# Two elementwise additions of a gated recurrent layer moved from VectorE into accumulating DMA transfers

### Which function is being tuned?

```python
xn = layernorm(x)                                   # over the 1024 features
# s: recurrence over time, projection, and a depthwise convolution of 5 taps
state = a * state + (1 - a) * xn[t]                 # a = sigmoid(decay_logit)
s = states @ W.T + b + depthwise_conv5(xn) + conv_b
# g: three rounds of a small network on xn, each turning the features
gf = global_net(mean_over_time(xn))                 # a scalar for each sequence
out = xn
for _ in range(3):
    h = gelu(out @ w1 + b1); h = gelu(h @ w2 + b2); h = gelu(h @ w3 + b3)
    tf = sigmoid(h @ w4 + b4)
    out = out + (0.1 + range_ * (0.7*gf + 0.3*tf - 0.5) * 2) * twist(out)
return x + s * silu(out)
```

### Which lines change?

The normalisation `(x - mean) * rstd` and the last step `x + 0.5 * (s * g)` keep their results, with these differences.

- The statistics stage now stores minus the mean, ahead of the reciprocal deviation, for each chunk.
- A chunk's tile `xn` is first filled with minus the mean, broadcast from the scratch tensor over partitions and feature blocks (1 MB written, by SyncE's queue). GpSimd then issues a transfer that adds `x` from DRAM onto it. VectorE keeps one multiplication by the reciprocal deviation.
- The factor 0.5 moves into ScalarE's eviction of `s`. VectorE's finish writes `s * g` straight into the output tile, GpSimd issues a transfer that adds `x` onto it, and the store waits for that transfer. The load of `x` into the output tile and VectorE's last addition go.

```diff
@@ sync engine
             def x_load(k):
-                sync.dma_start(out=xn[k % 3][:], in_=xt[k]).then_inc(s_x[k % 3], 16)
+                sync.wait_ge(s_scr, 64 if k < 2 else 64 * NGRP)
+                nm = scr[k * 512:k * 512 + TT].partition_broadcast(P).unsqueeze(1).broadcast_to([P, NCH, TT])
+                sync.dma_start(out=ct(xn[k % 3]), in_=nm).then_inc(s_nm[k % 3], 16)
...
-                sync.dma_start(out=MR[:], in_=scr[k * 512:(k + 1) * 512].partition_broadcast(P)).then_inc(s_mr, 16)
+                sync.dma_start(out=RS[:], in_=scr[k * 512 + TT:(k + 1) * 512].partition_broadcast(P)).then_inc(s_mr, 16)
 
             ring_load(0)
             ring_load(1)
-            x_load(0)
             ring_load(2)
             ring_load(3)
-            x_load(1)
             w_load(0)
             ring_load(4)
             w_load(1)
+            x_load(0)
             mr_load(0)
+            x_load(1)
             ring_load(5)
             mr_load(1)
             ring_load(6)
...
                     x_load(k + 2)
                     mr_load(k + 2)
-                if k < NT:
-                    if k < 2:
-                        sync.wait_ge(s_z, NT)
-                    else:
-                        sync.wait_ge(s_out[k % 2], 16 * (k // 2))
-                    sync.dma_start(out=xr[k % 2][:], in_=xt[k]).then_inc(s_xr[k % 2], 16)
-                if k >= 1:
-                    sync.wait_ge(s_fin, k)
+                if k >= 1:
+                    sync.wait_ge(s_xa[(k - 1) % 2], 16 * ((k - 1) // 2 + 1))
                     sync.dma_start(out=yt[k - 1], in_=xr[(k - 1) % 2][:]).then_inc(s_out[(k - 1) % 2], 16)
@@ gpsimd
+            def add_x(k):
+
+                pool.wait_ge(s_nm[k % 3], 16 * (k // 3 + 1))
+                pool.dma_start(out=xn[k % 3][:], in_=xt[k], accum_op=ALU.add).then_inc(s_x[k % 3], 16)
+
+            def add_residual(k):
+                pool.wait_ge(s_fin, k + 1)
+                pool.dma_start(out=xr[k % 2][:], in_=xt[k], accum_op=ALU.add).then_inc(s_xa[k % 2], 16)
+
             for g in range(NGRP):
                 pool.wait_ge(s_mrT, g + 1)
...
+                if g == 0:
+                    add_x(0)
+                    add_x(1)
                 if g == 2:
                     halo(0)
-            for k in range(1, NT):
-                halo(k)
+            for k in range(NT):
+                if k + 2 < NT:
+                    add_x(k + 2)
+                if k + 1 < NT:
+                    halo(k + 1)
+                if k >= 1:
+                    add_residual(k - 1)
+            add_residual(NT - 1)
@@ scalar engine
                     a = act.activation(out=ct(sv_[k % 2])[:, e, :], in_=bank[:, m * TT:(m + 1) * TT],
-                                       func=AF.Identity, bias=bsum[:, e:e + 1])
+                                       func=AF.Identity, scale=0.5, bias=bsum[:, e:e + 1])
@@ vector engine
                 dve.wait_ge(s_x[k % 3], 16 * (k // 3 + 1))
                 dve.wait_ge(s_mr, 16 * (k + 1))
-                dve.tensor_sub(out=x4, in0=x4,
-                               in1=mr4[:, :, 0, :].unsqueeze(1).broadcast_to([P, NCH, 2, P])).then_inc(s_ln1, 1)
-                dve.wait_ge(s_ln1, k + 1)
-                dve.tensor_mul(out=x4, in0=x4,
-                               in1=mr4[:, :, 1, :].unsqueeze(1).broadcast_to([P, NCH, 2, P])).then_inc(s_xn, 1)
+                dve.tensor_mul(out=ct(xn[k % 3]), in0=ct(xn[k % 3]), in1=whole(RS)).then_inc(s_xn, 1)
...
                 dve.wait_ge(s_ev, 4 * k + 4)
-                dve.tensor_mul(out=Gb[:], in0=Gb[:], in1=sv_[k % 2][:]).then_inc(s_f2, 1)
-                dve.wait_ge(s_f2, k + 1)
-                dve.wait_ge(s_xr[k % 2], 16 * (k // 2 + 1))
-                dve.scalar_tensor_tensor(out=xr[k % 2][:], in0=Gb[:], scalar=0.5, in1=xr[k % 2][:],
-                                         op0=ALU.mult, op1=ALU.add).then_inc(s_fin, 1)
+                if k >= 2:
+                    dve.wait_ge(s_out[k % 2], 16 * (k // 2))
+                dve.tensor_mul(out=xr[k % 2][:], in0=Gb[:], in1=sv_[k % 2][:]).then_inc(s_fin, 1)
```

More of the change, by code:

```diff
@@ L143, in build_nc @@
         sd = sb("sd", [P, NB], F32)
+        mv = sb("mv", [P, 2, 8], F32)
         mrT = [sb(f"mrT{i}", [P, 32], F32) for i in range(2)]
@@ L146, in build_nc @@
         rmsum = sb("rmsum", [P, 1], F32)
-        MR = sb("MR", [P, 512], F32)
+        RS = sb("RS", [P, TT], F32)
         xn = [sb(f"xn{i}", [P, NCH * TT], F32) for i in range(3)]
@@ L190, in build_nc @@
         s_mr = sem("s_mr")
+        s_nm = [sem(f"s_nm{i}") for i in range(3)]
+        s_xa = [sem(f"s_xa{i}") for i in range(2)]
         s_scr = sem("s_scr")
-        s_xr = [sem(f"s_xr{i}") for i in range(2)]
         s_out = [sem(f"s_out{i}") for i in range(2)]
@@ L200, in build_nc @@
         s_wc = sem("s_wc")
+        s_bs = sem("s_bs")
         s_w1n = sem("s_w1n")
         s_ag = sem("s_ag")
+        s_mn = sem("s_mn")
         s_ve = sem("s_ve")
@@ L212, in build_nc @@
         s_ga = sem("s_ga")
-        s_ln1 = sem("s_ln1")
         s_xn = sem("s_xn")
@@ L234, in build_nc @@
         s_f1 = sem("s_f1")
-        s_f2 = sem("s_f2")
         s_fin = sem("s_fin")
@@ L432, in evict @@
                 bank = filled(("a", k, d))
+                if k == 0 and d == 0:
+                    act.wait_ge(s_bs, 1)
                 if d == 0 and k >= 2:
@@ L531, in _ @@
             dve.wait_ge(s_small, 32)
-            dve.scalar_tensor_tensor(out=bsum[:], in0=svec[:, SV_BATT:SV_BATT + 8], scalar=1.0,
-                                     in1=svec[:, SV_CONVB:SV_CONVB + 8], op0=ALU.mult, op1=ALU.add)
+            dve.tensor_add(out=bsum[:], in0=svec[:, SV_BATT:SV_BATT + 8], in1=svec[:, SV_CONVB:SV_CONVB + 8])
             dve.tensor_scalar(out=half_b[:], in0=srb[:, 0:2], scalar1=0.5, scalar2=None, op0=ALU.mult)
@@ L541, in _ @@
             dve.wait_ge(s_set, 1)
+            dve.tensor_scalar(out=bsum[:], in0=bsum[:], scalar1=0.5, scalar2=None, op0=ALU.mult).then_inc(s_bs, 1)
             def stats(g):
@@ L552, in stats @@
                 for b in range(4):
-                    i = dve.bn_aggr(out=stat[:, g, 2 * b:2 * b + 2], in_=bnst[:, b, :, :])
+                    i = dve.bn_aggr(out=mv[:, g % 2, 2 * b:2 * b + 2], in_=bnst[:, b, :, :])
                 i.then_inc(s_ag, 1)
                 dve.wait_ge(s_ag, g + 1)
-                ms = stat[:, g, 0:8].rearrange("p (b s) -> p b s", s=2)
-                dve.tensor_scalar(out=sd[:, 4 * g:4 * g + 4], in0=ms[:, :, 1], scalar1=float(EPS),
+                mean_var = mv[:, g % 2, :].rearrange("p (t b s) -> p t b s", t=2, b=2)
+                dve.tensor_scalar(out=sd[:, 4 * g:4 * g + 4].rearrange("p (t b) -> p t b", t=2),
+                                  in0=mean_var[:, :, :, 1], scalar1=float(EPS),
                                   scalar2=None, op0=ALU.add).then_inc(s_ve, 1)
+                dve.tensor_scalar(out=stat[:, g, 0:8].rearrange("p (t s b) -> p t s b", t=2, s=2)[:, :, 0, :],
+                                  in0=mean_var[:, :, :, 0], scalar1=-1.0,
+                                  scalar2=None, op0=ALU.mult).then_inc(s_mn, 1)
             def inverse(g):
-                ms = stat[:, g, 0:8].rearrange("p (b s) -> p b s", s=2)
+                rs = stat[:, g, 0:8].rearrange("p (t s b) -> p t s b", t=2, s=2)[:, :, 1, :]
                 dve.wait_ge(s_sq, g + 1)
-                dve.reciprocal(out=ms[:, :, 1], in_=sd[:, 4 * g:4 * g + 4]).then_inc(s_r, 1)
+                dve.reciprocal(out=rs, in_=sd[:, 4 * g:4 * g + 4].rearrange("p (t b) -> p t b", t=2)).then_inc(s_r, 1)
                 dve.wait_ge(s_r, g + 1)
+                dve.wait_ge(s_mn, g + 1)
                 if g >= 2:
@@ L569, in normalise @@
             def normalise(k):
-                x4 = xn[k % 3][:].rearrange("p (c b q) -> p c b q", c=NCH, b=2)
-                mr4 = MR[:].rearrange("p (b s q) -> p b s q", b=2, s=2)
                 dve.wait_ge(s_x[k % 3], 16 * (k // 3 + 1))
                 dve.wait_ge(s_mr, 16 * (k + 1))
-                dve.tensor_sub(out=x4, in0=x4,
-                               in1=mr4[:, :, 0, :].unsqueeze(1).broadcast_to([P, NCH, 2, P])).then_inc(s_ln1, 1)
-                dve.wait_ge(s_ln1, k + 1)
-                dve.tensor_mul(out=x4, in0=x4,
-                               in1=mr4[:, :, 1, :].unsqueeze(1).broadcast_to([P, NCH, 2, P])).then_inc(s_xn, 1)
+                dve.tensor_mul(out=ct(xn[k % 3]), in0=ct(xn[k % 3]), in1=whole(RS)).then_inc(s_xn, 1)
             def scan(k):
@@ L726, in _ @@
             inverse(7)
-            ms = stat[:, :, 0:8].rearrange("p g (b s) -> p g b s", s=2)
+            ms = stat[:, :, 0:8].rearrange("p g (t s b) -> p g t s b", t=2, s=2)
             dve.wait_ge(s_r, NGRP)
-            settle(dve.tensor_mul(out=rm[:].rearrange("p (g b) -> p g b", g=NGRP), in0=ms[:, :, :, 0], in1=ms[:, :, :, 1]))
+            dve.wait_ge(s_mn, NGRP)
```

(6 more changed lines are left out.)

### What did one profiled run look like?

The page is one execution under the profiler, slowest core; times in us unless marked ns, Lnnn a source line. Parts: engine busy times, 40 slices in busy tenths (PEclk is TensorE's granted clock), DMA queues, the critical chain, the costliest instruction groups (busy, mean ns, idle before and its releaser), DMA issues.

```text
span 881.5 us, 16565 instructions; the slowest of 8 cores (871.6 to 881.5 us)
## 1 busy us (share of the span) xinstructions
PE 723.2 (82%) x5916; PEld 569.8 (65%) x5916; DVE 690.8 (78%) x948; ACT 500.3 (57%) x1047; POOL 62.1 (7%) x113
## 2 busy tenths in 40 slices
PE   0223589958999999999999999999999999999930
PEld 0000054326887878787878888888888787878820
DVE  3214546334699999999999999999999999999876
ACT  1000053124776767686868676776767676767540
POOL 6000110200001010101001010101010101010000
PEclk9965699967999999999999999999999999999965
DMA  8991375120031313131213223141313131220211
GB/s 201 260 183 62 110 236 192 49 108 1 1 109 49 109 49 109 49 109 49 109 55 103 90 67 110 47 148 48 119 48 109 48 109 49 109 97 1 97 48 48
DMA packets 20223, 81.35 MB, mean 92 GB/s; under 512 B 2736, under 2 KB 5808, under 8 KB 14000
## 3 DMA queue, kind: packets, MB, share of 16 engines
q1 hardware_dynamic: 14944, 75.55, 24.6%
q0 software_dynamic: 5200, 4.75, 3.9%
HBM read 68.20 MB, written 16.81 MB: 96 GB/s over the span
## 4 chain that ended last, share of the span: by engine, by line
DVE 35%; PE 27%; issue 17%; DMA 10%; ACT 8%; DVEq 1%; SPq 1%; POOL 0%; ACTq 0%; POOLq 0%
PE pb L807 8%; DVE scanb L586 8%; PE pb L837 5%; ACT h L410 5%; DVE Vs L655 4%; PE pb L772 4%; DVE xn L574 4%; DVE Gb L695 4%; DVE Gb L691 4%; DMA Gb<-x_n 4%; PE pb L840 3%; DMA scr_stats<-mrT 3%; DVE pre L654 2%; PE pb L817 2%; DMA xr<-x_n 2%
## 5 line engine op out<-in xcount | busy, mean ns | idle before, releaser
L807 PE MATMUL pb<-h,w2b 128*128 128x256 bf16 x1536 | 186.0, 277 | 28.5 <-ACT h L410 28.2
L807 PEld LDWEIGHTS pb<-h,w2b 128*128 128x128 bf16 x1536 | 148.9, 99 | 61.1 <-issue 42.4
L410 ACT ACTIVATE h<-pre,svec_s 128x256 bf16<-128x256 f32 x256 | 115.7, 518 | 119.6 <-DVE pre L634 75.9
L837 PE MATMUL pb<-svb,wtsb 128*128 128x256 bf16 x1024 | 132.7, 272 | 2.2 <-issue 1.1
L783 PE MATMUL pb<-xnb,w1b 128*128 128x256 bf16 x1024 | 124.6, 274 | 0.0
L837 PEld LDWEIGHTS pb<-svb,wtsb 128*128 128x128 bf16 x1024 | 98.9, 98 | 17.9 <-issue 6.5
L783 PEld LDWEIGHTS pb<-xnb,w1b 128*128 128x128 bf16 x1024 | 99.7, 98 | 15.3 <-issue 1.0
L417 ACT ACTIVATE h<-pb,svec_s 128x256 bf16<-128x256 f32 x192 | 78.7, 473 | 34.6 <-PE pb L807 34.4
L840 PE MATMUL pb<-xnb,diag 128*128 128x256 bf16 x640 | 91.0, 272 | 0.0
L795 PE MATMUL pb<-xnb,w1b 128*128 128x256 bf16 x512 | 87.3, 272 | 0.0
L586 DVE TENSOR_TENSOR_SCAN scanb<-a_s,carry,xn 128x256 f32<-128x256 f32 x128 | 83.9, 726 | 0.0
(11 more groups left out here) (100 smaller groups left out, 992.4 us busy)
## 6 DMA issues: line engine op xcount, KB each, us to landing
xn<-x_t SPq DMA_DIRECT2D x16, 1024.0 KB, 4.9
xr<-x_t SPq DMA_DIRECT2D x16, 1024.0 KB, 8.3
y_t<-xr SPq DMA_DIRECT2D x16, 1024.0 KB, 3.9
xr<-x_n SPq DMA_DIRECT2D x7, 1024.0 KB, 7.7
sret<-w_ret_t SPq DMA_DIRECT2D x4, 1024.0 KB, 26.5
MR<-scr_stats SPq DMA_DIRECT2D x16, 256.0 KB, 6.2
Zb<-x_n SPq DMA_DIRECT2D x3, 1024.0 KB, 10.7
Gb<-x_n SPq DMA_DIRECT2D x3, 1024.0 KB, 12.0
```

Source lines behind the costliest of these rows:

```text
L410: act.activation(out=h1[0][:, 2 * j + m, :], in_=pre[:, n % 4, m, :], func=AF.Gelu, bias=svec[:, SV_B1 + 2 * j + m:SV_B1 + 2 * j + m + 1]) ...
L807: i = pe.matmul(out=bank[:, m * TT:(m + 1) * TT], lhsT=w2b[:, cc, e * P:(e + 1) * P], rhs=h1[c == 0][:, cc, :], start=(cc == 0), stop=(cc ...
L837: pe.matmul(out=o, lhsT=wtsb[:, c, e * P:(e + 1) * P], rhs=svb[:, c, :], start=(c == 0), stop=False)
```

### What were the times without the change?

| quantity | value |
| --- | --- |
| median of 3 runs | 883.34 us |
| profiled execution, its time / span of its slowest core | 883.06 us / 881.5 us |
| spans of the 8 cores | 871.6 to 881.5 us |
| busy share of the span: TensorE, VectorE, ScalarE, GpSimd | 82%, 78%, 57%, 7% |
| 462 to 503 us: TensorE, VectorE, ScalarE busy (of 41.00 us) | 39.44, 39.38, 29.35 us |
| 462 to 503 us: granted TensorE clock, DMA share | 1.00, 0.25 |
| 0 to 60 us: VectorE busy, DMA share | 16.28 us, 0.97 |
| 840 to 881 us: TensorE, VectorE busy (of 41.00 us) | 8.26, 30.29 us |

### Did it help?

New time over old: 1.274, so slower.

With the change the kernel takes 1129.28 us (median of 4 runs, 1117.58 to 1141.32) against 883.29 us: a ratio of 1.274, 95% interval 1.264 to 1.285. The forecast was 867 us. Now and then the cores of one half of the chip run at a lower granted clock and an execution takes some per cent longer (here 1141.32 us, and once 939.91 us in the first experiment); the medians count such executions, the ratios leave them out.

What follows compares the result with a forecast made beforehand. TensorE was to replace VectorE as the bound, the period going from 41.98 to near 40.2 us with the transfers just hidden. Loop -22, end +4 and start +2 us gave -16 us: 867 us, between 848 and 903.

Steps and rivals of the forecast that it cites:

- the size of the fill: Steady loop, broadcast of 1 MB into xn: 6 us, taken from the nearest rows.
- The rival: Steady loop: accumulating transfer of 13 us or more, VectorE waits, period 43.2 us, kernel about 910 us; chance of slower 0.25.
- The accumulations: Steady loop, accumulating transfer onto xn: 8 us, twice the store's 3.9 us since it also reads its target.
- the arithmetic of the period: Steady loop, if VectorE waits: its own 37.1 us, minus the 15.4 us gap, plus the chain of two transfers.
- The hand-overs: Steady loop, between broadcast and accumulating transfer: handing the tile to GpSimd takes 1.5 us.
- The start: Kernel start: ring loads queue behind two broadcasts while two loads leave the saturated first 60 us, +2 us.
- The gain: Steady loop: period 1.8 us shorter over about 12 periods and a half, -22 us; whole kernel -16 us.
- TensorE was to take over: Steady loop: with two VectorE operations of 2.29 us gone, TensorE sets a period near 40.2 us.
- The tail: Kernel end: two VectorE operations go, -5 us; one accumulation with its issue enters before the last store, +9 us.

Runs made afterwards that it cites:

- the first experiment: The changed kernel with the fill of xn read from 1,024 different 1 KB pieces instead of one 1 KB row: 875.26 us, ratio 0.9878 to the kernel before.

### Why was the prediction wrong?

The kernel became 27% slower, 1129 against 883 us, because the broadcast that fills the tile of `xn` with minus the mean takes 26.1 us, and VectorE waits for it in every iteration. With the fill taken from 1,024 different places in pieces of the same 1 KB, and nothing else altered (the data in the tile is then not the mean), the fill took 5.1 us and the kernel 875.26 us, 1.2% faster than before the change (885.54 us on that chip). So the loss is the fill's, and it comes from reading a narrow place of DRAM over and over.

- **The step that failed: the size of the fill.** It was put at 6 us, from a broadcast of 256 KB that landed in 6.2 us and a plain load of 1 MB that landed in 4.9 us. It was 26.1 us: 1,024 pieces of 1 KB, all of one place. A fill of the same bytes in 512 pieces of one place of 2 KB took 13.0 us. So bytes were the wrong measure for it; whether the number of the pieces or the narrowness of the place is the right one, the runs don't separate. The row of 256 KB could not give this away: at 13.0 us / 512 for a piece its 128 pieces of 2 KB are an estimated 3.3 us, less than the 6.2 us that it took.
- **The rival was aimed at the wrong transfer.** The strongest way to the other side was an accumulating transfer of 13 us or more. The accumulations were sized well: 8 us was estimated, and they land in 8.1 and 8.7 us. The reason given, twice a store of 3.9 us because the target is read too, no run tests. The Trainium skill, page "DMA: Bandwidth & Descriptors", section on the anatomy of one DMA on the SWDGE path, fits a GpSimd transfer as 2.0 us plus its bytes at 436 GB/s, an estimate of 4.4 us for 1 MB. The accumulating transfer here took 8.1 us, so for that kind the measurement decides.
- **The mechanism and the arithmetic of the period held.** The period was put as 37.1 us of VectorE's own work, less the 15.4 us between freeing the tile and its normalisation, plus the path of the two transfers. That path runs from 504.5 to 539.8 us after the change, 35.3 us, which makes 57.0 us; the mean of twelve periods is 57.0 us. The hand-overs took 0.8 us of it, where 1.5 us was put. With the path at 35.3 us in place of 15.5 us the same formula would have given the result of the loop.
- **The start was undersized for the same reason.** Two fills stand ahead of a ring load in SyncE's queue at the start, where +2 us was allowed: the loop's first waiting fill comes 32.2 us later than before. With the fast fill, in the same order, it comes 1.1 us later. The fall of TensorE's granted clock, to 0.50 from 531 to 536 us (the lower of its two levels) once it has waited, is a consequence: the chain runs through the transfers and VectorE there, and the period comes out at 57.0 us without a term for the clock.
- **The gain was oversized as well, from 22 us of loop to about 15.** With two VectorE operations less, TensorE was to take over at a period of 40.2 us. It did take over, but at 40.8 us (the mean of twelve periods with the fast fill), against 42.1 us before; it still stands idle for 0.7 of 41.00 us. Even with a fast fill the kernel gains some 11 us (1.2%), not 16.
- **The tail was about right.** After VectorE's last operation the end comes 12.7 us later with the fast fill (860.0 to 872.7 us) against 4.2 us before (877.3 to 881.5 us): +8.5 us, for which +9 us was put. From the issue of the last transfer into `xn` to the end of VectorE's last operation it is 3.0 us shorter, where -5 us was put.
- **The second half of the change paid nothing even with a fast fill.** With the residual alone moved into a transfer the kernel took 874.14 us, a ratio of 0.9875 (0.9857 to 0.9893); with both additions moved and a fast fill it took 875.26 us. After the first operation is gone TensorE is busy for 40.35 of 41.00 us, and VectorE's 37.5 us or 34.9 us of work make no difference. The half that cost some 250 us had nothing to win once the other was done. The normalisation's half alone, with a fast fill, was not run.

### What carries over to other kernels?

Don't price a broadcast from DRAM by its bytes alone: look at how many pieces it reads of how narrow a place. A megabyte as 1,024 repeats of 1 KB took 26 us, and as 128 repeats of 8 KB 5 us, so a row laid out in DRAM at the width of the tile before it is broadcast is worth a try; no run here did that with the mean itself, or shows what the wider store costs. Before work is moved off an engine in two steps, see whether the first already brings the next engine to its limit; here one operation of 2.3 us less was all that VectorE could turn into time. A transfer inserted between the freeing of a tile and its next use is worth a formula, the engine's own work less the old gap plus the new path, and every transfer on that path needs a duration from a row of its own kind.

### What did the runs show of the hardware?

Broadcasts of 1 MB from a narrow place are slow in proportion to their pieces: the medians are 26.1 us / 1,024 = 25.5 ns for each piece of 1 KB and 13.0 us / 512 = 25.4 ns for each of 2 KB. Twice the pieces is also half the width of the place, and no run separates the two. At 25.4 ns, 128 pieces of 8 KB would need an estimated 3.3 us, less than a plain load's 4.9 us, and they showed nothing of it (5.3 us). It doesn't take one single place: eight places 8 KB apart, each read by all 128 partitions, were as slow (27.7 us). Pieces of 1 KB by themselves cost little: 1,024 of them from different places landed in 5.1 us. The Trainium skill, page "DMA: Bandwidth & Descriptors", section "Why small descriptors are slow (HBM only)", names a fixed overhead of each packet, 27% at 256 bytes; the 5.1 us, against 4.9 us for a plain load, show little of it at 1 KB.

The 25 ns are no constant. In the chains that ended last on the eight cores of the changed kernel, equal fills took from 18.4 to 28.5 us; on seven of the eight the first was the shortest. With the 1 KB read from `x` in place of the scratch tensor, cores 4 and 5 took 16.7 and 16.2 us and the other six 27.3 to 27.9 us in one and the same execution. What in the memory makes repeated reads queue, whether the cores disturb each other, and whether the eight places would be fast at another distance stay open.
